# Attention over sorted edges: a lag of eleven pairs, a join spread over more pairs, and matmuls of constants in two gaps

### What is the reference?

```python
q = (nfeat @ Wq.T).reshape(n, HEADS, HEAD_DIM) / SCALING
k = (nfeat @ Wk.T).reshape(n, HEADS, HEAD_DIM)
v = (nfeat @ Wv.T).reshape(n, HEADS, HEAD_DIM)
attn = jnp.einsum('ehd,ehd->eh', k[src], q[dst])
attn = attn + attn_bias
m = jax.ops.segment_max(attn, dst, num_segments=n)
a = jnp.exp(attn - m[dst])
s = jax.ops.segment_sum(a, dst, num_segments=n)
a = a / s[dst]
out = jax.ops.segment_sum(v[src] * a[:, :, None], dst, num_segments=n)
return out.reshape(n, FEAT) @ Wo.T
```

### What was edited?

The lag between a pair's product and its weighing goes from 10 to 11 pairs. The ring of one-hots goes from 14 to 15 pairs; the ring of gathered keys and values stays at 14 (OHR). The steps of the join move to other places in the order of all three engines. TensorE multiplies constants (WARM = 5 matmuls, 512 columns each in bf16, result overwritten) in front of pair_sum in the second and third pair of a join. The tile numbers are kept once by pair and loaded into registers every eight pairs instead of every four. Some small tiles move to other memory to make room.

```diff
-LAG = 10
+LAG = 11
+OHN = 15
+WARM = 5
...
-            def __init__(self, eng, k):
-                self.eng, self.k, self.held = eng, k, None
+            def __init__(self, eng, row):
+                self.eng, self.row, self.held = eng, row, None
...
                 if r % U == 0:
-                    self.held = loaded(self.eng, bs_row[self.k], t, NB - 1)
+                    self.held = loaded(self.eng, self.row, t, NB - 1)
...
             def pair_onehots(u):
-                if u >= OHR:
-                    act.wait_ge(s_("a_sum"), u - OHR + 1)
+                if u >= OHN:
+                    act.wait_ge(s_("a_sum"), u - OHN + 1)
...
             for s in range(-3, NP + LAG + 2):
                 g, r = s // GP - 1, s % GP
                 joined = 0 <= g < GROUPS
+                if joined and r == 3:
+                    shares_out(g)
                 if s + 1 >= 0 and s + 1 < NP:
                     pair_turned(s + 1)
                 if s + 3 < NP:
                     pair_onehots(s + 3)
-                if r == 3 and 0 <= g + 1 < GROUPS:
+                if r == 4 and 0 <= g + 1 < GROUPS:
                     nodes_in(g + 1)
-                if r == 5 and 0 <= g + 1 < GROUPS:
+                if r == 6 and 0 <= g + 1 < GROUPS:
                     nodes_out(g + 1)
                 if 0 <= s - LAG < NP:
                     pair_tail(s - LAG)
                 if joined and r == 1:
                     factors(g)
+                if joined and r == 2:
                     exponentials(g)
-                    shares_out(g)
-                if joined and r == 2:
+                if joined and r == 3:
                     rescale_out(g)
...
+            tiles_of_pairs = Tiles(ET.PE, pair_tile)
+            warm_w, warm_x = ident[:, 0:P // 2].bitcast(BF16), iota_f[:, 0:256].bitcast(BF16)
...
-                tile = tiles.at(2 * u, 2 * u % U)
+                tile = tiles_of_pairs.at(u, u % U)
...
-            def pair_sum(v):
+            def pair_sum(v, idle):
+                if v > 1:
+                    pe.wait_ge(s_("a_add"), v - 1)
+                for _ in range(idle):
+                    pe.matmul(PS[4 + v % 2], warm_w, warm_x, start=True, stop=True)
                 pe.wait_ge(s_("a_weigh"), v + 1)
                 pe.wait_ge(s_("a_tail"), v + 1)
-                if v > 1:
-                    pe.wait_ge(s_("a_add"), v - 1)
...
-                if r == 4 and 0 <= g + 1 < GROUPS:
+                if r == 5 and 0 <= g + 1 < GROUPS:
                     turn_nodes(g + 1)
                 if joined and r == 0:
                     turn_scores(g)
+                if joined and r == 1:
                     ends_by_head(g)
+                if joined and r == 3:
+                    rescale(g)
+                if s - LAG >= 0:
+                    pair_sum(s - LAG, WARM if joined and r in (1, 2) else 0)
                 if joined and r == 1:
                     carries_out(g)
+                if joined and r == 2:
                     turn_shares(g)
-                if joined and r == 2:
-                    rescale(g)
-                if s - LAG >= 0:
-                    pair_sum(s - LAG)
...
+            dve.tensor_copy(pair_tile, rows4[:, 0:T:2]).then_inc(s_("a_tab"), 1)
...
-            held = Tiles(ET.DVE, 0)
+            held = Tiles(ET.DVE, pair_tile)
...
-                tile = held.at(2 * v, 2 * v % U)
+                tile = held.at(v, v % U)
...
                 if s < NP:
                     pair_product(s)
+                if joined and r == 2:
+                    group_shares(g)
+                if s < NP:
+                    pair_score(s)
                 if joined and r == 1:
                     group_carries(g)
-                if s < NP:
-                    pair_score(s)
-                if joined and r == 0:
-                    tile_maxima(g)
-                if joined and r == 1:
-                    group_shares(g)
                 if 0 <= s - LAG < NP:
                     pair_weigh(s - LAG)
                 if s - LAG - 1 >= 0:
                     pair_add(s - LAG - 1)
+                if joined and r == 0:
+                    tile_maxima(g)
```

More of the change, by code:

```diff
@@ L191, in gnn_kernel @@
         Q = sb("Q", [P, NB * D])
-        S = sb("S", [P, T * H])
+        S = sb("S", [P, T * H + P])
         rec = sb("rec", [P, T * RECW], I32)
@@ L241, in gnn_kernel @@
         dstl = sb("dstl", [P, T])
-        rows4 = sb("rows4", [1, 4 * T], I32)
+        pair_tile = iota_f[0:1, P:P + NP].bitcast(I32)
+        rows8 = sb("rows8", [H, 4 * T], I32)
+        rows4 = rows8[0:1, :]
         bs_row = [rows4[:, 0:T], rows4[:, T:2 * T]]
@@ L295, in gnn_kernel @@
         dg = spare[:, 7 * P + 2 * FW:8 * P + 2 * FW]
-        assert X_CUT > 0 and SLOTS_KV * KW + 8 * P + 2 * FW <= NG_ROWS + 2 * NWT * P + NB * D
+        assert X_CUT > 0 and SLOTS_KV * KW + 8 * P + 2 * FW + 6 * GRP <= NG_ROWS + 2 * NWT * P + NB * D
         raw = A[:, :]
@@ L309, in gnn_kernel @@
         neg16 = sb("neg16", [P, GRP])
-        Dm = sb("Dm", [P, 2, GRP])
-        fe = sb("fe", [P, 2, GRP])
+        small_at = 8 * P + 2 * FW
+        Dm = spare[:, small_at:small_at + 2 * GRP].rearrange("p (a t) -> p a t", a=2)
+        fe = spare[:, small_at + 2 * GRP:small_at + 4 * GRP].rearrange("p (a t) -> p a t", a=2)
         far = sb("far", [P, 2])
         cr = sb("cr", [H, 2 * (GRP + 1)])
-        cy = sb("cy", [H, 2, GRP])
+        cy = spare[0:H, small_at + 4 * GRP:small_at + 6 * GRP].rearrange("p (a t) -> p a t", a=2)
         Ml = sb("Ml", [H, 2])
@@ L319, in gnn_kernel @@
         OHR = SLOTS_KV // 2
-        ohr = S[:, 0:OHR * 2 * P].rearrange("p (u j n) -> p u j n", j=2, n=P)
-        by_group = S[0:H, OHR * 2 * P:OHR * 2 * P + 4 * GROUPS].rearrange("p (k g) -> p k g", k=4)
+        ohr = S[:, 0:OHN * 2 * P].rearrange("p (u j n) -> p u j n", j=2, n=P)
+        at_group = T + 2 * T2 + NK
+        by_group = rows8[:, at_group:at_group + 4 * GROUPS].bitcast(F32).rearrange("p (k g) -> p k g", k=4)
         ncont, nF0, brk = by_group[:, 0, :], by_group[:, 1, :], by_group[:, 2:4, :]
-        assert OHR * 2 * P + 4 * GROUPS <= T * H
+        assert OHN * 2 * P <= T * H + P and at_group + 4 * GROUPS <= 4 * T
         ohTr = oh[:, :, :].rearrange("p (u j) n -> p u (j n)", j=2)
@@ L732, in pair_onehots @@
                 act.wait_ge(s_("a_abs"), 2 * u + 2)
-                act.activation(ohr[:, u % OHR], tabs_[:, u % 2], ACT.Relu, bias=ones[:, 0:1], scale=-1.0
+                act.activation(ohr[:, u % OHN], tabs_[:, u % 2], ACT.Relu, bias=ones[:, 0:1], scale=-1.0
                                ).then_inc(s_("a_oh"), 1)
@@ L1000, in turns @@
                 return stage
-            tiles = Tiles(ET.PE, 0)
+            tiles = Tiles(ET.PE, bs_row[0])
             def pick_rows(t, r, turn):
@@ L1054, in _ @@
             pe.wait_ge(s_("n1_kv"), NB)
+            pe.wait_ge(s_("a_tab"), 1)
+            tiles_of_pairs = Tiles(ET.PE, pair_tile)
+            warm_w, warm_x = ident[:, 0:P // 2].bitcast(BF16), iota_f[:, 0:256].bitcast(BF16)
             def pair_turn(u):
@@ L1058, in pair_turn @@
                     pe.wait_ge(s_("a_ohT"), u - 1)
-                pe.transpose(PS[u % 2][:, 0:P], ohr[:, u % OHR, 0], ident[:, :])
-                pe.transpose(PS[u % 2][:, P:2 * P], ohr[:, u % OHR, 1], ident[:, :]).then_inc(s_("a_turn"), 1)
+                pe.transpose(PS[u % 2][:, 0:P], ohr[:, u % OHN, 0], ident[:, :])
+                pe.transpose(PS[u % 2][:, P:2 * P], ohr[:, u % OHN, 1], ident[:, :]).then_inc(s_("a_turn"), 1)
             def pair_pick(u):
-                tile = tiles.at(2 * u, 2 * u % U)
+                tile = tiles_of_pairs.at(u, u % U)
                 pe.wait_ge(s_("a_ohT"), u + 1)
@@ L1070, in pair_pick @@
                           ).then_inc(s_("a_pick"), 1)
-            def pair_sum(v):
+            def pair_sum(v, idle):
[3 more added lines that the diff above has]
+                    pe.matmul(PS[4 + v % 2], warm_w, warm_x, start=True, stop=True)
                 pe.wait_ge(s_("a_weigh"), v + 1)
                 pe.wait_ge(s_("a_tail"), v + 1)
-                if v > 1:
-                    pe.wait_ge(s_("a_add"), v - 1)
                 ps = PS[4 + v % 2][:, 0:WW]
-                pe.matmul(ps, ohr[:, v % OHR, 0], sums_in[:, v % 2, 0], start=True, stop=False)
-                pe.matmul(ps, ohr[:, v % OHR, 1], sums_in[:, v % 2, 1], start=False, stop=True
+                pe.matmul(ps, ohr[:, v % OHN, 0], sums_in[:, v % 2, 0], start=True, stop=False)
+                pe.matmul(ps, ohr[:, v % OHN, 1], sums_in[:, v % 2, 1], start=False, stop=True
                           ).then_inc(s_("a_sum"), 1)
@@ L1523, in _ @@
             dve.sem_inc(s_("n1_free"), 1)
+            dve.tensor_copy(pair_tile, rows4[:, 0:T:2]).then_inc(s_("a_tab"), 1)
+            dve.wait_ge(s_("a_tab"), 1)
             link2(dve.tensor_copy(HMT.rearrange("p (t h) -> p t h", h=H), ident[0:H, None, 0:H].to_broadcast([H, GRP, H])))
```

### What did one profiled run look like?

How to read it: one execution, slowest core, us unless ns; L and a number is a source line. 1 busy time by engine, 2 the same in 40 slices (tenths; PEclk the granted TensorE clock), 3 DMA queues, 4 the chain that set the end, 5 groups by cost and what they waited for, 6 DMA issues and landing times.

```text
span 3345.4 us, 47991 instructions
## 1 busy us (share of the span) xinstructions
PE 2561.6 (77%) x10110; PEld 1620.8 (48%) x10111; DVE 1921.4 (57%) x5153; ACT 943.1 (28%) x2558; POOL 1293.9 (39%) x1595
## 2 busy tenths in 40 slices
PE   1057777775997877777777776777779999989997
PEld 0034434443775655555555554333336665446654
DVE  5866666664665348888888886677750004550003
ACT  0012222221001345555545541355520003550000
POOL 0747777776552045555555540000002220004442
PEclk7578788887998989999999996788889999999999
DMA  3034432223883156666555551133324441007786
GB/s 108 0 120 109 109 107 96 100 98 114 258 257 119 48 169 161 158 160 159 160 155 158 159 141 74 59 124 127 130 89 145 142 141 52 0 1 239 256 283 219
DMA packets 311977, 443.75 MB, mean 133 GB/s; under 512 B 178515, under 2 KB 217393, under 8 KB 310999
## 3 DMA queue, kind: packets, MB, share of 16 engines
q0 software_dynamic: 100144, 332.85, 32.5%
q1 hardware_dynamic: 207640, 105.25, 11.3%
q10 hardware_dynamic: 3982, 3.24, 0.3%
HBM read 326.29 MB, written 121.27 MB: 134 GB/s over the span
## 4 chain that ended last, share of the span: by engine, by line
PE 48%; DVE 17%; issue 11%; POOL 9%; DMA 8%; ACT 6%; SPq 1%; DVEq 0%; POOLq 0%; ACTq 0%
PE PSA L981 16%; POOL tab_m L484 6%; PE PSA L1078 5%; DMA tab_m<-arena,posi 5%; PE PSA L1079 4%; PE PSA L1068 3%; PE PSA L1185 3%; PE PSA L1069 3%; PE PSA L936 3%; PE PSA L961 2%; PE PSA L1187 2%; DMA arena<-tab_m 2%; DVE oh L1457 2%; ACT arena L835 1%; ACT PSA L837 1%
## 5 line engine op out<-in xcount | busy, mean ns | idle before, releaser
L527 POOL DMA_DIRECT2D arena<-tab_A x375 | 201.4, 537 | 1087.3 <-PE PSA L981 626.1
L512 POOL DMA_INDIRECT arena<-tab_kv,srci x464 | 440.0, 948 | 362.4 <-DVE work L1652 261.4
L484 POOL DMA_INDIRECT tab_m<-arena,posi x464 | 452.6, 976 | 180.5 <-issue 104.6
L1008 PE MATMUL PSA<-arena,ohT 128*128 x928 | 369.3, 491 | 46.9 <-DVE arena L1432 25.8
L1432 DVE TENSOR_SCALAR arena<-PSA,rec 128x256 f32<-128x256 f32 x464 | 223.9, 482 | 180.5 <-DMA tab_m<-arena,posi 170.0
L673 ACT COPY ohT<-PSA 128x128 f32<-128x128 f32 x464 | 123.0, 265 | 627.4 <-PE PSA L999 622.2
L981 PE MATMUL PSA<-arena 128*128 128x384 f32 x1000 | 281.3, 446 | 6.9 <-DMA arena<-tab_A 6.9
L981 PE MATMUL PSA<-arena,Q 128*128 128x384 f32 (+1 forms) x1000 | 277.1, 437 | 3.4 <-DMA arena<-tab_A 2.4
L1185 PE MATMUL PSA<-S,oh 128*128 128x320 bf16 x544 | 190.1, 350 | 98.5 <-ACT PSA L837 56.5
L1078 PE MATMUL PSA<-work,S 128*128 128x280 f32 x464 | 182.0, 476 | 88.6 <-issue 60.3
L961 PE MATMUL PSA<-arena,oh 128*128 128x256 f32 x896 | 210.2, 388 | 50.0 <-DVE oh L1457 47.5
(11 more groups left out here) (358 smaller groups left out, 4431.5 us busy)
## 6 DMA issues: line engine op xcount, KB each, us to landing
arena<-tab_A POOLq DMA_DIRECT2D x375, 320.0 KB
tab_A<-arena SPq DMA_DIRECT2D x125, 320.0 KB, 2.1
arena<-tab_m SPq DMA_DIRECT2D x224, 129.0 KB, 3.3
arena<-tab_m POOLq DMA_DIRECT2D x224, 129.0 KB
cells<-tab_m SPq DMA_DIRECT2D x544, 1.0 KB
rec<-tab_rec SPq DMA_DIRECT2D x464, 6.5 KB
tab_m<-arena,posi POOLq DMA_INDIRECT x464
arena<-tab_kv,srci POOLq DMA_INDIRECT x464
```

The lines of the kernel that those rows point to most:

```text
L484: pool.indirect_dma_start(tab_m[0:E, :], bass.IndirectOffsetOnAxis(ap=posi[:, t:t + 1], axis=0), G[:, t % GR, :MW], None, bounds_check=E - ...
L512: pool.indirect_dma_start(arena[:, slot * KW:(slot + 1) * KW], None, tab_kv, bass.IndirectOffsetOnAxis(ap=srci[:, t:t + 1], axis=0)).then_ ...
L527: pool.dma_start(AB[:, i % NA, :], tab_A[i % NK // NB, i % NB]).then_inc(ab_in[i % NA], 16)
L1008: pe.matmul(PS[4 + r % PR][:, 0:D], ohT[:, r % 4, :], X[:, ds(tile * D, D)], start=True, stop=True).then_inc(s_("send_sel"), 1)
```

### How fast was the old version?

| what | value |
|---|---|
| time, median of three runs | 3342.83 us |
| profiled execution, its own time | 3347.09 us |
| its span | 3345.4 us |
| busy in a window of about one group (1509.6 to 1538.6 us, 29.00 us) | PE 22.21, DVE 24.82, ACT 14.95, POOL 16.14 us |
| granted TensorE clock in that window, of full speed | 0.94 |
| DMA share and rate in that window | 0.68, 162 GB/s |
| DVE by pair, mean of one: L1550, L1560, L1652, L1672 | 684, 684, 700, 441 ns |
| PE by tile, mean of one: L1068, L1069, L1078, L1079 | 410, 398, 476, 428 ns (each line has two matmul records a pair) |
| ACT by pair, mean of one: L730 (two a pair), L733, L740, L749 | 394, 508, 365, 204 ns |
| POOL L512, the gather, mean of one (two a pair) | 948 ns |

### Did it help?

Run time stayed within half a per cent, down by 0.23%.

The changed kernel took 3336.93 us (median of nine runs, 3332.24 to 3344.17) beside 3345.95 us for the kernel before (nine runs, 3341.45 to 3352.33): a ratio of 0.9977, 95% interval 0.9967 to 0.9986. It is 0.23% faster, some 8 us, where 23 us were forecast.

What follows compares the result with a forecast made beforehand. Plain pairs bound by a ring of PE and ACT, gain only from the join: about 2.7 us a group less new waits, net 0.8 to 1.0, 24 us in all, drain costing 2 us; 3320 us, between 3298 and 3349.

Steps and rivals of the forecast that it cites:

- The clock's term: Product after the join: waits 1.39 us a group for picks on a slowed clock; constants in two gaps remove most.
- The step that failed: In the join: the carry's matmul, now behind a sum, makes VectorE wait some 0.5 us a group.
- the drain: End of the attention stage: one more step of drain costs 2 us.
- The other two terms of the order: In the join: VectorE's 1.3 us scan wait goes; the shares' copy makes the fourth pair's sum about 1.2 us late.
- plain pairs: Pairs outside the join: bound by a ring of PE and ACT whose wait stays, so they keep their time.
- The way to the other side: Gathers get three pairs to land, not four; at about 5 us, plain pairs 3.1 us, about 3385 us; slower: 0.14.

### Why was the prediction too high?

The forecast was 3320 us, a gain of 23 us; the kernel gained about 8 us (3336.93 against 3345.95 us, ratio 0.9977). The direction was right, the sum too large. The main cause of what was measured: the constants hold TensorE's clock, which is worth about 40 us, and the new order of the join gives some 33 us of it back, most of that through one small matmul that now stands behind a sum: the carry's, which hands the maxima carried over from other tiles to VectorE's shares.

**The clock's term was right.** The forecast put 1.39 us a group on the slowed picks after the join. (A group's time is here that from one group's last score to the next one's, 28 in all; whole groups are the second to the 27th of them, as sums are still missing in the first and one-hots run out in the last.) In the kernel before, TensorE stood idle 2.21 us ahead of the turned shares, then the granted clock fell to half (1.2 GHz), and a group that runs through at 2.4 GHz took 26.08 us where nearly all others took 27.3 to 27.6 us and three 28.9. Summed over 28 steps from group to group that is 770.2 us against 25.5 + 27 x 26.08 = 729.7, or 40 us (1.5 us a group). It is shown by itself: the old order with nothing but constants in its two gaps took 3301.73 us, 0.9879 of before, every whole group at 26.08 us and clock 1.00; the change without its constants took 3406.76 us, 1.0181 of before, with the clock down in every whole group. The Trainium skill, page "TensorE: Matmul & The Clock Gate", section "HAM oscillation — how this bites in real kernels", tells of a loop in which TensorE waits for a transfer in every turn and starts every turn at the throttled clock. The traces agree that the fall comes back with every turn, with a clock of 0.94 or 0.88 in each whole group but one before and 1.00 where the gaps were filled; the longest gap of a group here, 2.21 us, is shorter than the waits of that loop.

**The step that failed is the price of the carry's matmul behind a sum.** The forecast put it at 0.5 us a group of VectorE's time, some 14 us in all. With that matmul ahead of the sum and all else as in the change, the kernel took 3300.97 us, 0.9874 of before and 34 us less than the change by the ratios; the stage took 766.9 instead of 798.4 us. Part of it is what the forecast had in mind: VectorE waited 0.68 us for the matmul, and with the wait gone the step from sum to sum fell from 5.25 to 4.48 us, 0.77 us a group or 21 us. Another part the forecast did not count at all: in the change the clock still fell in three groups, at 2.4 us each, 7 us; with the matmul moved it fell in no whole group. The two parts together make 1.0 us a group, twice the forecast. The rest of the stage's 31.5 us lies mostly in the first window and the drain, 2 us each, and is not shown to come from this matmul. What sets those three groups apart from the others, whose longest gap was also 1.39 us, was not found.

**The other two terms of the order held, but only as a pair.** The forecast counted VectorE's 1.3 us before the maxima scan as won, and took 1.2 us from it for the copy of the shares, which stands ahead of ScalarE's other work: together about nothing. The wait did go, from 37.5 to 5.0 us. Yet with the carry's matmul ahead of the sum a group at full clock took 26.08 us, the same as the old order with constants, which keeps its scan wait (38.2 us). So the spread of the join over more pairs bought nothing, with what it cost the plain pairs (below) counted in. The join is a chain that passes between VectorE, TensorE and ScalarE: at full clock the change shortens the first two steps from sum to sum by 1.3 and 1.4 us and lengthens the third by 2.6, the fourth by 0.6 and the fifth by 0.3. What the scan's wait and the copy of the shares are worth one without the other was not measured. With these terms and the clock's, but without the carry's, the forecast's own sum would be a gain of some 37 us (an estimate: 24 us, 29 times 0.5 us more, less 2 us of drain); measured were 42 us by the ratio and 38 us in the stage.

**Plain pairs did not keep their time.** The forecast said that the pairs outside the join would. From sum to sum they went from 2.66 to 2.70 us, because the sum's wait for the adds had moved from last to first place; with it last again they took 2.66 us, and a group 26.64 instead of 26.85 us, about 6 us in all.

**The drain was undersized.** From the last group's scores to the last add it grew from 21.0 to 25.3 us, where 2 us were forecast. In sum, against before: 40.5 us off for the clock; on for the order at full clock 20.8 (27 times 0.77 us), for the three groups 7.1, for the last two groups' times 2.8, for the drain 4.3; off for a shorter start and first window 1.4. That leaves 6.9 us off, as the stage measures (805.3 to 798.4 us).

**The way to the other side did not come.** The forecast had feared that gathers with three pairs instead of four to land would hold up plain pairs. From the second group to 1930 us products waited for them 1.5 us in all. In the last two groups' times they do wait for gathers; so they do in the last of the old order with constants, which keeps its lag and rings and took 27.84 us there. Why these gathers are late was not looked for.

### What carries over to other kernels?

Before pricing a new order, find a turn of the loop that ran at full clock: here one group of 26.08 us in the profile before told what constants alone would give, and that the new order was dearer. An engine's wait in a chain that passes between engines is not yet time to be won: here 32.5 us of such waiting went, and a group at full clock was no shorter. Count the chain from one fixed event to the next, step by step, in both orders. And a step that others wait for should not stand behind work that nobody waits for yet: one small matmul moved ahead of a sum was worth 1%.

### What did the runs show of the hardware that was not expected?

- Filling TensorE's gaps with matmuls of constants cost nothing in the old order: 12 of them in a group, 2.93 us of busy time, and every step from sum to sum stayed within 0.01 us of the undisturbed group.
- A gap of 1.39 us beside filled ones was followed by a fall of the clock in three groups of the change and not in the others; with 1.11 us in the same place, the carry's matmul moved, it fell in no whole group of one profile.
- Of three waits before a matmul, it matters which comes last: with the one that really blocks (for the tail copy) in last place the matmul started 0.36 us after the copy's start, and with a wait behind it that was already met 0.32 us after; this came back in every plain pair (2.70 against 2.66 us).
